# Group norm inside an attention pipeline: two small products take other places in the static order of TensorE and VectorE

## The edit

On TensorE, G1 goes from behind the P step of slot 1 to the end of slot 0, and G0 from ahead of the fifth q projection (Q 4) to behind it. On VectorE the reading of G1 goes to the end of slot 0, E goes ahead of the P step of slot 1, and the reading of G0 goes from ahead of the softmax of slot 8 to behind it. The ring's banks follow TensorE's list, so G0 and Q 4 trade places in it too. The lists of ScalarE, GpSimd and SyncE stay.

```diff
 PE_ORDER = (
-    each("S", 0, 0) + each("P", 1, 10) + each("Z", 2, 5) + each("V", 0, 0) + each("K", 0, 1)
-    + each("S", 0, 1) + each("P", 1, 11) + each("G", -1, 1) + each("V", 0, 1) + each("G", -1, 2) + each("Y", 1, 0)
+    each("S", 0, 0) + each("P", 1, 10) + each("Z", 2, 5) + each("V", 0, 0) + each("K", 0, 1) + each("G", -1, 1)
+    + each("S", 0, 1) + each("P", 1, 11) + each("V", 0, 1) + each("G", -1, 2) + each("Y", 1, 0)
...
-    + each("S", 0, 8) + each("P", 0, 6) + each("G", -2, 0) + each("Q", -1, 4, 5)
+    + each("S", 0, 8) + each("P", 0, 6) + each("Q", -1, 4) + each("G", -2, 0) + each("Q", -1, 5)
...
 DVE_ORDER = (
-    each("S", 0, 0) + each("D", -1, 1) + soft(0) + each("Z", 2, 4) + each("V", 0, 0) + each("Z", 2, 5)
-    + each("S", 0, 1) + each("G", -1, 1) + each("K", 0, 1) + each("P", 1, 11) + each("E", -1, 0) + soft(1)
+    each("S", 0, 0) + each("D", -1, 1) + soft(0) + each("Z", 2, 4) + each("V", 0, 0) + each("Z", 2, 5) + each("G", -1, 1)
+    + each("S", 0, 1) + each("K", 0, 1) + each("E", -1, 0) + each("P", 1, 11) + soft(1)
...
-    + each("S", 0, 8) + each("Q", -1, 3) + each("G", -2, 0) + soft(8) + each("Q", -1, 4) + each("B", -2, 0)
+    + each("S", 0, 8) + each("Q", -1, 3) + soft(8) + each("G", -2, 0) + each("Q", -1, 4) + each("B", -2, 0)
```

## The computation

```python
# x: (64, 14, 14, 768) float32, 12 heads of 64
def _gn(v, G=32, eps=1e-5):
    g = v.reshape(B_, H_, W_, G, C_ // G)
    m = jnp.mean(g, axis=(1, 2, 4), keepdims=True)
    s = jnp.var(g, axis=(1, 2, 4), keepdims=True)
    return ((g - m) / jnp.sqrt(s + eps)).reshape(v.shape)

def attention(x, ...):
    qkv = x @ qkv_w.T + qkv_b              # low-rank terms are added to q and v
    attn = q * scale @ k.T + rel_h + rel_w # 196 x 196 for each image and head
    return (softmax(attn) @ v) @ proj_w.T + proj_b

out = x + attention(_gn(x))
```

## Where the time went without the edit

| | before |
|---|---|
| median of 3 runs | 3306.41 us (3306.01 to 3306.46) |
| profiled execution: its own time / its span | 3306.87 us / 3304.9 us |
| TensorE matmul busy | 3199.2 us, 97% |
| VectorE busy | 2751.1 us, 83% |
| ScalarE busy | 2125.2 us, 64% |
| GpSimd busy | 35.2 us, 1% |
| chain that ended last | PE 65%, DVE 22%, ACT 7%, issue 3%, DMA 1% |

### Profiler output for the unedited kernel

How to read it: one execution, slowest core, us unless ns; L and a number is a source line. 1 busy time by engine, 2 the same in 40 slices (tenths; PEclk the granted TensorE clock), 3 DMA queues, 4 the chain that set the end, 5 groups by cost and what they waited for, 6 DMA issues and landing times.

```text
span 3304.9 us, 78573 instructions
## 1 busy us (share of the span) xinstructions
PE 3199.2 (97%) x31280; PEld 1996.5 (60%) x31280; DVE 2751.1 (83%) x5490; ACT 2125.2 (64%) x5491; POOL 35.2 (1%) x65
## 2 busy tenths in 40 slices
PE   7499999999999999999999999999999999999999
PEld 4255666666666666666666666666666666666665
DVE  7688888888888888888888888888888888888875
ACT  2366666666666666666666666666666666666664
POOL 0100000000000000000000000000000000000000
PEclk9799999999999999999999999999999999999999
DMA  3157765667776666766666776566776666776656
GB/s 130 39 104 140 141 124 117 123 129 143 142 130 122 118 133 136 144 137 119 119 129 129 149 137 123 118 122 133 143 141 127 123 122 132 138 142 133 119 107 127
DMA packets 1265503, 420.09 MB, mean 127 GB/s; under 512 B 1092754, under 2 KB 1245026, under 8 KB 1265138
## 3 DMA queue, kind: packets, MB, share of 16 engines
q1 hardware_dynamic: 1248898, 376.49, 59.6%
q10 hardware_dynamic: 16240, 38.58, 3.9%
HBM read 86.60 MB, written 38.54 MB: 38 GB/s over the span
## 4 chain that ended last, share of the span: by engine, by line
PE 65%; DVE 22%; ACT 7%; issue 3%; DMA 1%; SPq 0%; POOL 0%; POOLq 0%
PE ring L633 34%; PE ring L700 13%; PE score L676 6%; DVE split L901 5%; ACT prob L786 5%; PE o_ps L690 5%; DVE sums L927 3%; DVE row_max L879 3%; PE ring L655 3%; PE ring L724 2%; DVE split L893 1%; DVE x_sb L951 1%; DVE rel_sb L872 1%; DVE k_lo L846 1%; DVE sums L932 1%
## 5 line engine op out<-in xcount | busy, mean ns | idle before, releaser
L633 PE MATMUL ring<-xn,w_hi 128*128 128x392 f16 x6912 | 1712.2, 328 | 12.1 <-DMA xn<-xs 12.0
L633 PE MATMUL ring<-xn,w_lo 128*128 128x392 f16 x3456 | 1133.1, 328 | 0.0
L786 ACT ACTIVATE prob<-score,neg_max,exp_scale 98x196 f32<-98x196 f32 x1536 | 769.8, 510 | 305.6 <-DVE neg_max L883 302.0
L633 PEld LDWEIGHTS ring<-xn,w_hi 128*128 128x128 f16 x6912 | 642.9, 96 | 481.0 <-DMA xn<-xs 11.9
L901 DVE SCALAR_TENSOR_TENSOR split<-prob,row_inv,split 98x196 f16<-98x196 f32 x1536 | 545.6, 418 | 9.0
L879 DVE TENSOR_REDUCE row_max<-score 98x4 f32<-98x784 f32 x384 | 372.2, 969 | 168.6 <-PE score L676 168.5
L633 PEld LDWEIGHTS ring<-xn,w_lo 128*128 128x128 f16 x3456 | 331.6, 96 | 244.0 <-issue 2.6
L700 PE MATMUL ring<-o_hi,w_hi 128*128 128x392 f16 x1116 | 368.0, 330 | 0.0
L700 PE MATMUL ring<-o_hi,w_lo 128*128 128x392 f16 x1116 | 367.1, 329 | 0.0
L700 PE MATMUL ring<-o_lo,w_hi 128*128 128x392 f16 x1116 | 367.1, 329 | 0.0
L796 ACT ACTIVATE split<-prob,row_inv 98x196 f16<-98x196 f32 x768 | 310.4, 454 | 72.5 <-DVE row_inv L887 71.7
(11 more groups left out here) (134 smaller groups left out, 4531.7 us busy)
## 6 DMA issues: line engine op xcount, KB each, us to landing
x_sb<-in_x ACTq DMA_DIRECT2D x32, 1176.0 KB
y_sb<-in_x SPq DMA_DIRECT2D x186, 196.0 KB
out<-y_sb SPq DMA_DIRECT2D x186, 196.0 KB
rel_q<-rel_sb SPq DMA_DIRECT2D x128, 122.5 KB, 2.3
stage<-in_L_conv_qkv_w SPq DMA_DIRECT2D x3, 2304.0 KB, 14.8
turned<-split SPq DMA_TRANSPOSE x384, 4.2
rel_q<-rel_sb SPq DMA_DIRECT2D x128, 24.5 KB, 2.2
v_tok<-v_split SPq DMA_TRANSPOSE x192, 3.7
```

Source lines behind the costliest of these rows:

```text
L633: last = T.matmul(ring[:, bank, 0:NT], w[:, c, 128 * j:128 * j + 128], xn[:, par, xx, :, c, 0:HALF], start=(c == 0 and part == 0), stop=(c ...
L786: last = A.activation(prob[:, head, half, :], score[0:HALF, head, TOK * half:TOK * half + TOK], ACT.Exp, bias=neg_max[:, k % 2, i:i + 1], ...
```

## A guess before measuring

The prediction took TensorE, busy for 97% of the span, to set the pace in the steady pairs. Its terms summed as 3306.4 - 9 - 6 + 2 = 3293 us, with 3282 to 3304 us as the range.

## Timing with the edit

The kernel needs nearly the same time, 0.29% less.

| | before | after |
|---|---|---|
| median (15 runs each) | 3306.90 us | 3297.96 us |
| ratio to before, 95% interval | | 0.9971 (0.9963 to 0.9979) |
| profiled execution: its own time / its span | 3306.87 / 3304.9 us | 3299.44 / 3297.5 us |
| TensorE matmul busy | 3199.2 us | 3202.7 us |
| first score matmul starts at | 160.88 us | 157.43 us |

The kernel became faster by about 9 us. One of the 15 runs after took 5400.81 us at a granted TensorE clock of 0.555; it is in the median and not in the ratio.

The account below looks back on a forecast made before the run.

Parts of the forecast that it names:

- TensorE sets the pace and the two touched waits count on it: Steady pairs: TensorE busy 97% of the span; waits touched at L736 (0.36 us a pair) and L740 (0.61 us).
- The means' product behind the fifth q projection gains 0.30 us a pair, 9 us: L736, steady pairs: sums are long there behind that projection, so 0.30 of 0.36 us is won, 31 x 0.30 = 9 us.
- The variance's half gains 0.2 us a pair, 6 us, bounded by o_lo: L740 and L700: diagonal runs ahead of o_lo, L700 starts near 1446.9 instead of 1447.12, 31 x 0.2 = 6 us.
- The waits of the start-up stay: Start-up, ahead of the steady pairs: its waits were claimed to remain, with no gain counted there.
- 2 us for waits that appear elsewhere: VectorE reads the variance (0.14 us) ahead of the row maximum, delaying the exponentials: 2 us taken off the gain.
- The strongest way to the other side: Later row maximum and o_lo cost TensorE 0.3 us net a pair: 3316 us; chance 0.07 for slower by over 0.2%.

Follow-up runs that it names:

- the means' half alone: Kernel before with only G0 behind the fifth q projection on TensorE and its reading behind slot 8's softmax on VectorE: 3300.93 us against 3306.86.
- this half alone: Kernel before with only G1 and its reading at the end of slot 0 and the diagonal ahead of o_lo: 3302.50 us against 3306.86.

## Afterwards

### Why the prediction was right in the total and wrong in its parts

The main cause of the measured 9 us is two gains of about the same size. The first is in the start-up: TensorE does the first pair's fifth q projection while it would stand idle 2.17 us for the second pair's sums, and in the traces the clock, which without the exchange fell to about 0.5 somewhere between there and the last position product, stays at 1.00. With this exchange alone the kernel took 3301.25 us instead of 3307.20. The second is in the steady pairs: the product that spreads the deviations (L740) and the one for the means (L736) no longer hold TensorE up. With the start-up left as before and all else changed the kernel took 3301.72 us.

The prediction said 3293 us with 3282 to 3304 as the range; measured were 3297.96 us, faster, and inside. Point by point:

- *TensorE sets the pace and the two touched waits count on it.* Right. The Trainium skill, page "Perfetto Trace Analysis", section "Identifying the Most-Contended Engine", warns that the matmul busy share is not a good measure of how close TensorE is to its roofline. The trace agrees: the busy time went from 3199.2 to 3202.7 us with the same 31,280 matmuls while the span fell by 7.4 us, so the share (97% both times) would not have shown the gain; starts of equal steps did.
- *The means' product behind the fifth q projection gains 0.30 us a pair, 9 us.* Right in its place, wrong in the sum. Slot 8 fell by 0.28 us a pair. But the first position product (L640) needs VectorE's last q part, and VectorE did not come earlier. In the steady pair read it began that part 11.40 us after slot 8's first score before, and 11.52 us with the change. TensorE arrived 0.28 us sooner, the copy of the means now stood in VectorE's chain, and slot 9 grew by 0.21 us. With the means' half alone the steady pairs kept 0.07 us each; with the copy put back ahead of the softmax, the loss in slot 9 fell to 0.135 us.
- *The variance's half gains 0.2 us a pair, 6 us, bounded by o_lo.* The bound was real: with only the diagonal put ahead of o_lo, L700 waited for o_lo 14 times and the kernel took 3304.30 us against 3306.86, not clear of no difference. With the variance read early as well, slot 1 fell by 0.35 us a pair in the mean, more than predicted: 0.06 us because the variance's product left it, and 0.29 us of the idle time ahead of L740, which went from 0.61 to 0.33 us a pair. The prediction took all 0.61 us for a wait for the diagonal; 0.33 us of it stay with the diagonal ready 0.38 us early. It also speaks of three products moved, where two are: L740 keeps its place and only its diagonal comes earlier. What the step left out is that the variance's own product is dearer in its new place: where it stands behind a PV product the stretch from slot 1's first score to the next projection is 0.06 us longer than without it (1.493 against 1.434 us), behind a full projection slot 0 is 0.20 us longer (7.98 to 8.18 us in undisturbed pairs). Slots 0 and 1 together fell by 0.25 us with this half alone, by 0.16 with the whole change but the start-up kept as before, and by 0.09 in the profile of the whole change.
- *The waits of the start-up stay.* This step failed, and it is the larger error. The product for the means is one step in the list but it also runs in the start-up, where its sums come late because x of the second pair has only just landed (x lands before the sum at 131.66 us begins). From this product to the first position product TensorE took 8.77 us before and 5.73 us after, one projection less, and the first score came 3.45 us earlier.
- *2 us for waits that appear elsewhere.* Mis-sized, and not from the later row maximum that was named for it. The wait at L640 alone costs 0.21 us over some 29 pairs, 6 us. That the total came out near is luck: the forecast had 13 us in the steady pairs and nothing in the start-up, the runs showed 5.5 and 5.9 us. The start-up's gain, left out, made up for most of what the steady pairs fell short.

A reason for the spread in slots 0 and 1: the wait for the diagonal also took up lateness. In a pair of the kernel before in which slot 0 came late, slot 1 was short:

```profile
1139.07 0.29 PE L676 MATMUL score<-k_hi,q_hi 64*98 64x196 f16 x2
...
1147.66 0.28 PE L676 MATMUL score<-k_hi,q_hi 64*98 64x196 f16 x2
...
1155.65 0.29 PE L676 MATMUL score<-k_hi,q_hi 64*98 64x196 f16 x2
```

8.59 and 7.99 us, in sum 0.19 us more than the usual 7.98 and 8.41, where slot 0 was late by 0.61. After the change slot 1 takes 7.93 us in every pair, and lateness in slot 0 counts in full. What makes slot 0 late in some pairs, mostly idle time ahead of the PV product, was not tried.

The strongest way to the other side, a later row maximum that costs TensorE 0.3 us net a pair, did not come: slots 2 to 7 and 11 kept their mean durations within 0.002 us.

### What to carry to other kernels

In a static order, a lifted wait may be worth only the distance to the next step that needs the same slow engine: look behind the wait for the next input from that engine and price both together. Go through the list once for the start-up too, where inputs are late for other reasons: one exchange there was worth as much here (5.9 us) as all the moves in the steady pairs (5.5 us). And move an engine's short reading step into a gap that the engine has anyway, not behind it: in the traces that was worth 0.08 us a pair in slot 9.

### What the runs showed of the hardware

A small float32 product does not have one price. The variance's product (98x64 weights, one column) added 0.06 us behind a PV product and 0.20 us behind a 128x128 projection, where its weight load stood idle 0.32 us before it. That idle time does not explain the difference, as the score's weight load had as much in this place before.

In the start-up the order of steps also changed the clock. The busy table by stretch (start:end, us, busy time of PE, PEld, DVE, ACT and POOL, granted clock, DMA share, GB/s) before, at the position products:

```profile
145.00:148.00 3.00, 2.94 (x74) 2.43 (x74) 0.00 (x0) 1.33 (x2) 0.00 (x0) 0.52 0.02 5
```

and with only the start-up's exchange, at the same products, which start 3 us earlier:

```profile
142.00:145.00 3.00, 2.92 (x124) 2.46 (x128) 0.53 (x1) 1.89 (x3) 0.00 (x0) 1.00 0.02 5
```

Before, the granted clock was 0.52 there, nearly all at 1.2 GHz; TensorE had stood idle 2.17 us ahead of L736 and 2.44 us ahead of L640. With the first of these gaps filled it was 1.00, 2.4 GHz. From the first position product to the first score it took 15.82 us before and 15.14 us with the exchange, so there the clock and what hangs on it were worth up to 0.7 us of the 3.65. The Trainium skill, page "TensorE: Matmul & The Clock Gate", section "Part 1: The HAM clock gate", says that the slow clock is the default and activity releases it; these two rows agree.

The trace of the kernel before is the mild case. In the three other traces without the exchange the clock fell right behind the first gap as well; with the steady pairs alone changed, for instance, it was 0.75 from 136 to 142 us (0.50 from 136 to 139):

```profile
136.00:142.00 6.00, 6.00 (x29) 3.09 (x28) 0.89 (x3) 1.06 (x2) 0.00 (x0) 0.75 0.00 0
```

In these three, L736 to the first position product took 10.45 us, and 8.77 us in the trace of before, where this stretch ran at 1.00: the slow clock there cost another 1.7 us. In all four traces with the exchange the clock was 1.00 from the fifth q projection to the last position product. So the gap costs its own idle time and the slow matmuls behind it.
